# The split of the maxima on GpSimd, and one packed bank for both token tiles of the attention output

## The edit

The four operations that split the maxima go from VectorE to GpSimd; the two that were copies become additions of zero. The transposes of the attention output take a permutation matrix PICK in place of the identity, so that the 36 used rows of a quad of heads come first, and each transpose is written 36 columns after the one before. Both token tiles then fit one bank, and one reciprocal and one product normalise them. The positions in the head loop and the order after the last batch change with it. The helper `used_rows_first` builds PICK on the host, and one more load brings it in.

```diff
-PE_AT = dict(values=(4, 6, 8, 9, 13, 15), turn_x=7, q=8, k=9, v=11, turn_max=11, turn_y0=3, turn_y1=7, turn_y_back=10, out=15)
-ACT_AT = dict(normalise=4, modulate=7, copy_v=13, copy_ot0=9, copy_ot1=1, copy_mt=11, copy_yt=10)
+PE_AT = dict(values=(4, 6, 8, 9, 13, 15), turn_x=7, q=8, k=9, v=11, turn_max=11, turn_y=3, turn_y_back=6, out=15)
+ACT_AT = dict(normalise=4, modulate=7, copy_v=13, copy_ot0=9, copy_ot1=1, copy_mt=11, copy_yt=7)
-DVE_AT = dict(y0=4, y1=7, q=8, k=9, split=8, add=15)
+DVE_AT = dict(y=4, q=8, k=9, add=15)
...
+            def split_max(b):
+                wait(pool, max_ready, b.count(HEADS, HEADS))
+                wait(pool, mT_ready, b.count(1, 0))
...
+                pool.tensor_tensor(part[:, :, :, 0, :], nm, NZERO[:, :, :, :], ALU.add).then_inc(mpart_step, 1)
+                wait(pool, mpart_step, b.count(3, 1))
+                pool.tensor_tensor(NREST[:, :, :, :], nm, part[:, :, :, 0, :], ALU.subtract).then_inc(mpart_step, 1)
+                wait(pool, mpart_step, b.count(3, 2))
+                pool.tensor_tensor(part[:, :, :, 1, :], NREST[:, :, :, :], NZERO[:, :, :, :], ALU.add).then_inc(mpart_step, 1)
+                wait(pool, mpart_step, b.count(3, 3))
+                pool.tensor_tensor(part[:, :, :, 2, :], NREST[:, :, :, :], part[:, :, :, 1, :],
+                                   ALU.subtract).then_inc(mparts_ready, 1)
...
                 if b.plus(-1).exists():
                     gate_weights(b.plus(-1))
+                if b.plus(1).exists():
+                    split_max(b.plus(1))
                 if b.plus(3).exists():
                     rotate_and_split(b.plus(3))
...
+            def normalise_y(b):
+                wait(dve, y_turned, b.count(1, 1))
+                wait(dve, yT_ready, b.count(1, 0))
+                y = PB[:, 0:TILES * HEADS * (HEAD_DIM + 1)].rearrange("p (n c) -> p n c", c=HEAD_DIM + 1)
+                dve.reciprocal(RDEN[:, :, :].rearrange("p t h -> p (t h)"), y[:, :, HEAD_DIM]).then_inc(rden_ready, 1)
+                wait(dve, rden_ready, b.count(1, 1))
+                dve.tensor_tensor(YN[:, :, :].rearrange("p t (h d) -> p (t h) d", d=HEAD_DIM), y[:, :, 0:HEAD_DIM],
+                                  RDEN[:, :, :].rearrange("p t h -> p (t h)").unsqueeze(2).to_broadcast(
+                                      [LANES, TILES * HEADS, HEAD_DIM]), ALU.mult).then_inc(y_normed, 1)
...
-                        if h == DVE_AT["y0"]:
-                            normalise_y(tail, 0)
-                        if h == DVE_AT["y1"]:
-                            normalise_y(tail, 1)
+                        if h == DVE_AT["y"]:
+                            normalise_y(tail)
...
-                    if b.plus(1).exists() and h == DVE_AT["split"]:
-                        split_max(b.plus(1))
...
+            def turn_y(b):
+
+                wait(pe, ot_copied, b.count(2, 2))
+                wait(pe, mT_copied, b.capped(2))
...
+                for t in range(TILES):
+                    for q in range(HEADS // QUAD):
+                        at = (t * HEADS + q * QUAD) * (HEAD_DIM + 1)
+                        ins = pe.transpose(PB[:, at:at + LANES], OTS[:, q, t * LANES:(t + 1) * LANES], PICK[:, :])
                 ins.then_inc(y_turned, 1)
...
-                        if h == PE_AT["turn_y0"]:
-                            turn_y(tail, 0)
-                        if h == PE_AT["turn_y1"]:
-                            turn_y(tail, 1)
+                        if h == PE_AT["turn_y"]:
+                            turn_y(tail)
```

More of the change, by code:

```diff
@@ L67, in wait, with adaln_block @@
         engine.wait_ge(sem, value)
-def adaln_block(nc: bass.Bass, x, wq, wk, wv, wo, rope, eye, c_t, wmod, k0, k1, k2, scales, gate_rows, out):
+def adaln_block(nc: bass.Bass, x, wq, wk, wv, wo, rope, eye, pick, c_t, wmod, k0, k1, k2, scales, gate_rows, out):
     f32, f32r, bf16, u8 = mybir.dt.float32, mybir.dt.float32r, mybir.dt.bfloat16, mybir.dt.uint8
@@ L94, in adaln_block @@
         EYE = sb("EYE", [LANES, LANES])
+        PICK = sb("PICK", [LANES, LANES])
         EYEB = sb("EYEB", [LANES, LANES], bf16)
@@ L118, in adaln_block @@
         NREST = sb("NREST", [LANES, TILES, 2, HEADS // 2])
+        NZERO = sb("NZERO", [LANES, TILES, 2, HEADS // 2])
         NPART = sb("NPART", [LANES, TILES, LANES], bf16)
@@ L162, in adaln_block @@
         eye_loaded, wqk_loaded, wv_loaded, wo_loaded = sem("eye_loaded"), sem("wqk_loaded"), sem("wv_loaded"), sem("wo_loaded")
+        pick_loaded = sem("pick_loaded")
         gates_loaded, rope_loaded = sem("gates_loaded"), sem("rope_loaded")
@@ L248, in _ @@
             sp.dma_start(WO[:, :], wo).then_inc(wo_loaded, 16)
+            sp.dma_start(PICK[:, :], pick).then_inc(pick_loaded, 16)
             load_x(3)
@@ L363, in second_part @@
                                    ALU.subtract).then_inc(part2, 1)
+            def split_max(b):
+                wait(pool, max_ready, b.count(HEADS, HEADS))
+                wait(pool, mT_ready, b.count(1, 0))
+                if b.known == 0:
+                    pool.wait_ge(npart_set, 2)
+                nm = NMAX[:, b.pair]
+                part = NPART[:, :, :].rearrange("p t (a c n) -> p t a c n", a=2, c=SLOTS)
+                pool.tensor_tensor(part[:, :, :, 0, :], nm, NZERO[:, :, :, :], ALU.add).then_inc(mpart_step, 1)
[6 more added lines that the diff above has]
+                                   ALU.subtract).then_inc(mparts_ready, 1)
             def gate_weights(b):
@@ L390, in _ @@
             pool.memset(NPART[:, :, :], 0.0).then_inc(npart_set, 1)
+            pool.memset(NZERO[:, :, :, :], 0.0).then_inc(npart_set, 1)
             constants(1)
@@ L405, in _ @@
             constants(3)
+            split_max(Batch(0, 0))
             iteration(Batch(0, 0))
@@ L437, in _ @@
             gate_weights(Batch(0, 12))
+            split_max(Batch(0, 14))
             gate_weights(Batch(0, 13))
             f_norm(0)
+            split_max(Batch(0, 15))
             gate_weights(Batch(0, 14))
@@ L495, in copy_ot @@
                 wait(act, pv_ready, b.count(4, 2 * half + 2))
-                wait(act, y_turned, b.count(2, 0))
+                wait(act, y_turned, b.count(1, 0))
                 act.activation(OTS[:, 2 * half:2 * half + 2, :], OT[:, :, :],
@@ L598, in _ @@
             f_relu(0, 1, 0)
+            copy_yt(last)
             f_relu(0, 1, 1)
-            copy_yt(last)
             f_relu(0, 1, 2)
@@ L900, in _ @@
                 maximum(Batch(0, 0), n)
-            split_max(Batch(0, 0))
             for h in range(LEAD):
@@ L915, in _ @@
             f_normalise(1)
-            normalise_y(last, 0)
+            normalise_y(last)
             low(0, 1, 0)
-            normalise_y(last, 1)
             h_high(1)
@@ L924, in _ @@
             f_aggregate(2)
+            add_attention(last)
             low(0, 1, 2)
             low(0, 1, 3)
-            add_attention(last)
             for kb in range(BLOCKS):
@@ L1027, in weigh_values @@
                     ins.then_inc(pv_ready, 1)
[L1029 to L1036, removed]
+            def turn_y(b):
+                wait(pe, ot_copied, b.count(2, 2))
+                wait(pe, mT_copied, b.capped(2))
+                if b.known == 0:
+                    pe.wait_ge(pick_loaded, 16)
+                for t in range(TILES):
+                    for q in range(HEADS // QUAD):
+                        at = (t * HEADS + q * QUAD) * (HEAD_DIM + 1)
+                        ins = pe.transpose(PB[:, at:at + LANES], OTS[:, q, t * LANES:(t + 1) * LANES], PICK[:, :])
                 ins.then_inc(y_turned, 1)
             def turn_y_back(b):
-                wait(pe, y_normed, b.count(2, 2))
+                wait(pe, y_normed, b.count(1, 1))
                 for t in range(TILES):
@@ L1216, in _ @@
             f_turn(1)
-            turn_y(last, 0)
+            turn_y(last)
             f_layer1(0, 0)
-            turn_y(last, 1)
+            turn_y_back(last)
             f_layer1(0, 1)
-            turn_y_back(last)
-            f_layer1(0, 2)
             pe.wait_ge(f_hT, 2)
             project_out(last)
+            f_layer1(0, 2)
             f_layer1(0, 3)
@@ L1249, in rope_table, with used_rows_first @@
     return table.reshape(LANES, 2, 2 * SEQ).astype(np.float32)
+def used_rows_first():
+    used = [32 * c + j for c in range(QUAD) for j in range(HEAD_DIM + 1)]
+    order = used + [p for p in range(LANES) if p not in used]
+    return np.eye(LANES, dtype=np.float32)[:, order]
 def kernel(**inputs):
@@ L1271 @@
         "eye": np.eye(LANES, dtype=np.float32),
+        "pick": used_rows_first(),
         "c_t": a["L0_c"].T,
```

## What the kernel has to compute

```python
h = layernorm(x) * (1 + ca) + sa
q, k, v = heads(h @ w_q.T), heads(h @ w_k.T), heads(h @ w_v.T)    # 16 heads of 8
att = softmax(rope(q) @ rope(k).T / sqrt(8))                      # 256 x 256 per head
x = x + ga * ((att @ v) @ w_o.T)
h = layernorm(x) * (1 + cb) + sb
x = x + gb * ffn(h)              # 256 -> 512 -> 512 -> 128, weights +1 or -1, ReLU
```

## Baseline

| | |
|---|---|
| time, median of 3 (lowest, highest) | 396.35 us (395.37, 398.07) |
| the profiled execution: time, span | 396.53 us, 394.4 us |
| TensorE matmul, busy | 363.6 us (92%) |
| VectorE, busy | 304.1 us (77%) |
| ScalarE, busy | 242.1 us (61%) |
| GpSimd, busy | 152.5 us (39%) |
| the chain that ended last | PE 75%, DVE 8%, ACT 8%, issue 4% |

### Its profile

The page is one execution under the profiler, slowest core; times in us unless marked ns, Lnnn a source line. Parts: engine busy times, 40 slices in busy tenths (PEclk is TensorE's granted clock), DMA queues, the critical chain, the costliest instruction groups (busy, mean ns, idle before and its releaser), DMA issues.

```text
span 394.4 us, 9452 instructions
## 1 busy us (share of the span) xinstructions
PE 363.6 (92%) x2989; PEld 205.1 (52%) x2989; DVE 304.1 (77%) x706; ACT 242.1 (61%) x479; POOL 152.5 (39%) x221
## 2 busy tenths in 40 slices
PE   4676898999999999999999999998999999999995
PEld 3531343444544444445444444433458888888883
DVE  2699868889889898898898988899365667666652
ACT  3200457678777786787777867878664455454542
POOL 7647216427346165273372562801302112222100
PEclk9955579999999999999999999999999999999998
DMA  6916103033032131230321312300000000000001
GB/s 182 284 49 206 35 1 96 22 76 81 24 89 60 33 93 25 68 93 7 86 65 28 93 40 53 88 7 3 9 2 0 27 27 0 27 27 27 27 12 43
DMA packets 35365, 21.79 MB, mean 55 GB/s; under 512 B 3200, under 2 KB 34960, under 8 KB 35216
## 3 DMA queue, kind: packets, MB, share of 16 engines
q1 hardware_dynamic: 35344, 21.52, 20.4%
HBM read 4.99 MB, written 2.11 MB: 18 GB/s over the span
## 4 chain that ended last, share of the span: by engine, by line
PE 75%; DVE 8%; ACT 8%; issue 4%; DMA 2%; POOL 2%; ACTq 1%; POOLq 0%; DVEq 0%; SPq 0%
PE OT L1024 13%; PE S L1012 13%; PE S L1131 8%; PE S L1132 8%; PE PA L967 7%; PE S L989 4%; PE PB L1036 4%; DVE NMAX L682 3%; ACT PT L492 3%; PE PA L1051 2%; ACT OTS L497 2%; PE PA L977 2%; PE S L1121 2%; PE PB L1140 2%; PE PB L1141 2%
## 5 line engine op out<-in xcount | busy, mean ns | idle before, releaser
L492 ACT ACTIVATE PT<-S 128x512 f32<-128x512 f32 x256 | 145.9, 600 | 54.6 <-PE S L1012 53.3
L682 DVE TENSOR_REDUCE NMAX<-S 128x2 f32<-128x512 f32 x256 | 166.3, 685 | 12.6 <-PE S L989 10.0
L989 PE MATMUL S<-ST 64*128 64x256 bf16 x512 | 96.5, 290 | 2.2 <-DVE NMAX L682 2.1
L1012 PE MATMUL S<-ST 64*128 64x256 bf16 x512 | 93.3, 278 | 4.0 <-ACT PT L492 2.2
L1024 PE MATMUL OT<-PT,VS 128*32 128x256 f32 x1024 | 82.7, 396 | 0.5 <-ACT PT L492 0.5
L1012 PEld LDWEIGHTS S<-ST 64*128 64x128 bf16 x512 | 31.7, 95 | 72.5 <-issue 36.6
L813 DVE SCALAR_TENSOR_TENSOR LO<-S,HI 128x512 fp32r<-128x512 f32 x64 | 41.7, 686 | 34.8 <-ACT HI L568 34.0
L341 POOL TENSOR_TENSOR QK<-TURNED 128x512 f32<-128x512 f32 x14 | 17.7, 1267 | 107.9 <-DVE TURNED L675 107.9
L568 ACT ACTIVATE HI<-S 128x512 fp32r<-128x512 f32 x60 | 32.8, 605 | 37.9 <-PE S L1132 37.9
L1131 PE MATMUL S<-HI,W 128*128 128x512 f32 x128 | 51.6, 403 | 0.0
L1132 PE MATMUL S<-LO,W 128*128 128x512 f32 x128 | 50.5, 394 | 0.0
(11 more groups left out here) (116 smaller groups left out, 477.0 us busy)
## 6 DMA issues: line engine op xcount, KB each, us to landing
ST<-QKP SPq DMA_DIRECT2D x96, 128.0 KB, 2.5
out<-OUT SPq DMA_DIRECT2D x8, 256.0 KB, 2.1
X<-in_x SPq DMA_DIRECT2D x1, 1024.0 KB, 8.8
GA<-gate_rows SPq DMA_DIRECT2D x1, 1024.0 KB, 5.2
ST<-MROW SPq DMA_DIRECT2D x16, 64.0 KB, 2.0
ST<-NOROW SPq DMA_DIRECT2D x12, 64.0 KB, 2.1
ROPE<-in_rope SPq DMA_DIRECT2D x1, 512.0 KB, 4.7
X<-in_x SPq DMA_DIRECT2D x1, 512.0 KB, 6.2
```

What stands on the lines that cost most here:

```text
L492: act.activation(PT[:, h % (2 * QUAD), :, :], S2[h % 2][:, :, :], ACT.Exp).then_inc(exp_ready, 1)
L682: dve.tensor_reduce(NMAX[:, b.pair, :, h % 2, h // 2], S1[s1_bank(h)][:, :, :], AX.X, ALU.max, negate=True).then_inc(max_ready, 1)
L989: ins = pe.matmul(S1[s1_bank(h)][:, t, :], rows[:, 0, t * LANES:(t + 1) * LANES], rows[:, 1, :], start=True, stop=True)
L1012: ins = pe.matmul(S2[h % 2][:, t, :], rows[:, 1, t * LANES:(t + 1) * LANES], rows[:, 0, :], start=True, stop=True)
```

## Timing with the edit

New time over old: 1.0158, so slower.

| | before | after |
|---|---|---|
| time, us | 395.94 | 401.88 and 403.29 |
| ratio, with its 95% interval | | 1.0158 (1.0085 to 1.0231) |
| span of the profiled execution, us | 394.4 | 401.4 |
| TensorE, VectorE, GpSimd busy, us | 363.6, 304.1, 152.5 | 362.4, 288.8, 168.0 |

A forecast was written before the change was run, and what follows sets the result against it. TensorE was taken to set the pace in attention (92% busy, 15.58 us a batch). Gains and waits netted to about 0.4 us lost in each of 15 batches, 6 us, tail neutral: 401.5 us predicted, range 392 to 406.

The forecast's parts named there:

- VectorE's relief is worth 0.1 us a batch: Attention loop: the split's four short operations leave VectorE for idle GpSimd; 0.1 us a batch booked as gained.
- The transposes cost the same, and shift head 4 and what follows by 0.6 us: TensorE: same eight transposes, second four moved from head 7 to head 3, shifting scores of head 4 onward by 0.6 us.
- The back-turn waits 0.4 us for the normalised output, at 3.1 us after the OTS copy: Back-turn at head 6: TensorE free since 2.7 us, input needs head 4's maximum, reciprocal and product; 0.4 us wait.
- The copy and the modulation then cost another 0.4 us: Ahead of the q projection: exp of head 7, YT copy and modulation in sequence (0.6, 0.3, 0.56); another 0.4 us.
- The 0.37 us of the back-turn come back at head 10, less what v then waits: Later in the batch: the back-turn's 0.37 us saved, partly lost again because v waits for the turned k.
- 0.4 us in each of 15 batches, 6 us: Whole attention loop: net loss about 0.4 us in each of 15 batches, 6 us; feed-forward tail neutral.
- The rival named in the forecast: Attention loop: transposes fill ScalarE's free time, VectorE's relief removes small waits; 0.4 us a batch gained, 390 us; faster by over 1%: 0.22.

## Looking back

### Why the prediction was right, and which of its terms were mis-sized

The forecast was 401.5 us, slower by some 5 to 6 us, for one reason: the attention loop gains next to nothing from a relieved VectorE, and the back-turn of the attention output (the transposes that turn it back after it is normalised), moved to head 6 of 16 from head 10, makes TensorE wait. The measured ratio of 1.0158 (1.0085 to 1.0231) bears it out, and so does the mechanism. That the size came so close is in part luck: a batch lost 0.52 us where 0.4 was booked, and the loss fell in twelve batches where fifteen were counted, so two errors cancelled.

**The main cause.** TensorE takes its matmuls in order, and the back-turn at head 6 came before its input was ready: between 60 and 263 us it waited 5.1 us for the normalised output, in 13 batches, a wait that the kernel before doesn't have, and all behind it came later. The input was late because VectorE's order has the maximum of head 4 ahead of the normalisation, and the scores of head 4 come only after eight transposes, 1.09 us. With the normalisation alone moved ahead of that maximum the kernel took 396.48 us on a chip where the kernel before took 396.04, a ratio of 1.0008 (0.9997 to 1.0019) in place of 1.0158, and a batch 15.64 us in place of 16.10. On the order of matmuls the Trainium skill, page "TensorE: Matmul & The Clock Gate", section "Step-by-step: what each phase is for", says that they stay in program order and only weight loads are pulled ahead; this trace agrees, since TensorE idled from 181.55 to 181.94 us with eight matmuls of weighted values behind the back-turn, whose exponentials ScalarE had finished at 181.03.

**The second cause.** The copy of the turned-back output stood ahead of the modulation on ScalarE, the scale and shift of the layer norm, which the q projection waits for. With that copy alone moved behind the modulation a batch took 15.94 us, so 0.16 us less. With both moves together it took 15.48 us, and the kernel 394.44 us.

The books of one steady batch close, in us. They start from the OTS copy, ScalarE's copy of the bank of weighted values that the transposes wait for. The first column is the time from its end to the q projection, the second from there to the projection of v, both from the timelines; the third is what the two add to or take from the batch before; the last is the distance between the OTS copies of two batches, measured by itself. For v, these are the lines of the kernels before and after:

```profile
183.65 0.71 PE L977 MATMUL PA<-WV,HT 128*128 128x128 f32 x4
...
188.56 0.71 PE L980 MATMUL PA<-WV,HT 128*128 128x128 f32 x4 [0.24 <-DVE TURNED L701]
```

| kernel | to q | q to v | sum against before | a batch |
|---|---|---|---|---|
| before | 5.06 | 4.05 | | 15.58 |
| after | 5.76 | 3.87 | +0.52 | 16.10 |
| back-turn and copy at head 10 | 5.10 | 4.04 | +0.03 | 15.61 |
| split back on VectorE | 5.76 | 3.93 | +0.58 | 16.16 |
| split alone on GpSimd | 5.07 | 4.05 | +0.01 | 15.58 |
| copy behind the modulation | 5.59 | 3.87 | +0.35 | 15.94 |
| normalisation one place earlier | 5.30 | 3.87 | +0.06 | 15.64 |
| normalisation and copy both moved | 5.14 | 3.87 | -0.10 | 15.48 |

Point by point:

- *VectorE's relief is worth 0.1 us a batch.* Too much: with the split alone moved to GpSimd VectorE's busy time fell by 12.4 us (304.1 to 291.7), but the kernel took 396.13 us against 396.60, ratio 0.9992 (0.9968 to 1.0016), and a batch stayed at 15.58 us.
- *The transposes cost the same, and shift head 4 and what follows by 0.6 us.* The cost was right: 0.66 and 0.59 us before, 1.09 us for the eight in one go, even 0.16 less. The shift was smaller, 0.43 us (1.09 less 0.66). Their place at head 3 is harmless too: with the back-turn at head 10 again, and the eight still together, the kernel took 396.98 us.
- *The back-turn waits 0.4 us for the normalised output, at 3.1 us after the OTS copy.* Right: 0.39 us, at 3.01 us; without the wait a batch is 0.46 us shorter. The reciprocal was booked at 0.25 and took 0.36, the product at 0.42 and took 0.42.
- *The copy and the modulation then cost another 0.4 us.* This term was mis-sized. The q projection came at 5.76 and not at 5.9 us after the OTS copy, so 0.70 us later than before and not 0.84. The wait for the normalised output makes 0.46 of it and the copy ahead of the modulation 0.17. The copy was booked at 0.3 us and lasts 0.38, but the modulation starts 0.26 us behind its start. Some 0.08 us is left when both are moved (5.14 against 5.06), and no run tells its cause.
- *The 0.37 us of the back-turn come back at head 10, less what v then waits.* Right in kind; no size was given for the net. From q to v it takes 3.87 us in place of 4.05, so 0.18 us, with v waiting 0.24 us for the turned k.
- *0.4 us in each of 15 batches, 6 us.* The loss was 0.52 us in a steady batch, and 6.3 us between the first and the last OTS copy. Of the fifteen distances between batches only the first twelve grew, by 6.5 us together; the last three took 43.06 us before and 43.09 after. The sum itself gives 402.35 us on 396.35, and the forecast stands 0.85 us below it without a reason. The first OTS copy came 0.6 us later, at 56.6 us, which is within the scatter: 55.4 to 56.6 us in all the kernels with the split on GpSimd.

The rival named in the forecast was that the transposes fill time which ScalarE leaves free, VectorE's relief removes small waits, and the kernel gains 0.4 us a batch. The first part holds as far as it goes: the eight transposes at head 3 cost no time (15.61 us a batch against 15.58), but they gain none either, and the relief gained nothing. There is a small gain elsewhere. With the orders on VectorE and ScalarE mended, the early back-turn makes a batch of 15.48 us, where the changed kernel with only the back-turn and its copy returned to head 10 has 15.61: 0.13 us better, and 0.10 better than the kernel before. Those two orders had to move with it.

### What to carry to other kernels

When a piece of an interleaved loop moves, each engine's order has to move with it: look for the operation that stands in front of the needed one and is itself idle-waiting (here VectorE idled 0.52 us before a maximum, and the input of the normalisation behind it arrived in that time). On the engine that sets the pace, place a piece where its input arrives, not where a gap seems to be. Here a wait of 0.39 us on TensorE cost 0.46 us a batch, while 12.4 us of work taken from VectorE, the next busiest engine, gained nothing.

### What the runs showed of the hardware

A copy of 128x32 to bf16 on VectorE took 0.17 us in the loop, but 1.80 us the first time. The timeline of the kernel before shows what ran beside it:

```profile
37.44 0.95 POOL L381 MEMSET ST<- 128x1024 f32 x1
37.51 1.80 DVE L692 CAST NPART<-NMAX 128x32 bf16<-128x32 f32 x1
38.33 0.95 POOL L382 MEMSET ST<- 128x1024 f32 x1
39.22 0.34 POOL L404 MEMSET NOROW<- 128x256 bf16 x1
```

The copy started while GpSimd filled ST, and ended at 39.31 us, when the second fill was over (39.28). The next copy, beside the following fill of 0.71 us, took 0.68 us. With the split put back on VectorE in the changed kernel the same first copy took 2.81 us, from 37.52 to 40.33: there it ended only when the last of five fills was over (40.29). Why it came in after two fills in one execution and after five in the other is not shown. The Trainium skill, page "SBUF — State Buffer", section "Who interferes with whom", says that casts of VectorE can take the port pair that it shares with GpSimd, and that the one who comes second is blocked fully; these traces agree, as all three copies ended with the end of a fill. In the kernel after the first split runs on GpSimd behind its own fills and ends 1.0 us later (41.50 us against 40.48), so the start gains nothing by the move.

The four operations of the split took 0.24 to 0.25 us each on GpSimd and 0.17 to 0.19 us on VectorE in the loop. The Trainium skill, page "GPSIMD Engine Reference", section "4.1 Engine selection", has GpSimd about half as fast for two inputs. At 128x32 the distance here is smaller: the subtractions, with two inputs on both engines, took 0.24 against 0.19 us. At 128x512 the trace comes near it, with 1.27 us against 0.69, where VectorE reads one of its inputs from PSUM.
